# A two-layer graph attention kernel: the second layer within the next chunk, a rebuilt end, and five raw slots

**Profile.** One profiled execution on the slowest core, in us unless ns is written; L12 is line 12 of the kernel. 1 busy time (PEld: TensorE's weight loads), 2 busy tenths in 40 slices (PEclk: granted clock), 3 DMA queues, 4 the chain that ended last, 5 costly groups with the idle time before them and its releaser, 6 DMA issues.

```text
span 912.8 us, 24114 instructions; the slowest of 8 cores (900.2 to 912.8 us)
## 1 busy us (share of the span) xinstructions
PE 726.9 (80%) x10690; PEld 679.9 (74%) x10690; DVE 676.7 (74%) x1320; ACT 209.2 (23%) x365; POOL 244.2 (27%) x157
## 2 busy tenths in 40 slices
PE   7968969778788787869878787879878787878661
PEld 2768868778788777869778787869778787878661
DVE  0599668886777778676777777777677777766988
ACT  4669961011011110101011110101011011101123
POOL 0000113231332314122332413123232403223653
PEclk9999999989999999999989999999999799999976
DMA  8999999999999999999999999999999999999200
GB/s 256 338 290 303 344 341 332 322 337 299 336 323 326 342 328 343 325 330 319 331 340 323 336 326 337 328 336 326 334 344 317 335 312 337 328 334 339 106 1 23
DMA packets 44375, 279.09 MB, mean 306 GB/s; under 512 B 5232, under 2 KB 6640, under 8 KB 11760
## 3 DMA queue, kind: packets, MB, share of 16 engines
q1 hardware_dynamic: 43552, 277.43, 91.2%
q10 hardware_dynamic: 720, 0.13, 0.1%
HBM read 277.02 MB, written 0.52 MB: 304 GB/s over the span
## 4 chain that ended last, share of the span: by engine, by line
DMA 37%; DVE 29%; PE 28%; issue 4%; ACT 2%; DVEq 0%; SPq 0%; ACTq 0%
DMA raw<-adj 37%; PE psum L473 16%; DVE masks L875 13%; PE psum L550 6%; DVE late L1010 3%; DVE y L912 2%; DVE stats L887 2%; PE psum L395 2%; PE psum L515 1%; PE psum L508 1%; DVE raw L994 1%; ACT own L660 1%; PE psum L413 1%; DVE mv L890 1%; DVE late L970 1%
## 5 line engine op out<-in xcount | busy, mean ns | idle before, releaser
L473 PE MATMUL psum<-rows,masks 128*128 128x129 f16 x8192 | 535.2, 224 | 145.9 <-DVE masks L875 133.5
L473 PEld LDWEIGHTS psum<-rows,masks 128*128 128x128 bf16 x8192 | 499.3, 100 | 172.3 <-DVE masks L875 163.7
L875 DVE TENSOR_SCALAR masks<-raw,wg 128x2048 bf16<-128x2048 int32 (+1 forms) x250 | 336.4, 1354 | 125.9 <-DMA raw<-adj 108.4
L1138 POOL TENSOR_TENSOR late<-own,late 128x512 bf16<-128x512 fp8e4 x112 | 182.2, 1632 | 513.6 <-DVE late L994 513.6
L550 PE MATMUL psum<-late 128*128 128x129 f16 x1792 | 126.3, 224 | 0.9 <-DVEq L1013 0.9
L550 PEld LDWEIGHTS psum<-late 128*128 128x128 bf16 x1792 | 114.0, 100 | 2.1 <-POOL late L1138 1.3
L994 DVE SCALAR_TENSOR_TENSOR late<-es_bc,neg_ed,own 128x512 bf16<-128x512 f32 x112 | 85.1, 759 | 0.1
L1010 DVE SCALAR_TENSOR_TENSOR late<-late,factors,psum 128x387 f32<-128x387 f32 (+1 forms) x120 | 49.8, 478 | 36.3 <-PE psum L550 36.3
L660 ACT ACTIVATE own<-masks 128x2048 fp8e4<-128x2048 bf16 x32 | 59.8, 1900 | 3.4 <-DVE masks L875 3.4
L1143 POOL TENSOR_TENSOR x_sums<-x_sums,x1T 128x512 f32<-128x512 f32 x16 | 28.5, 1779 | 108.5 <-ACT x1T L687 108.5
L671 ACT ACTIVATE staged<-psum 128x258 f32<-128x258 f32 x32 | 12.0, 385 | 165.9 <-PE psum L473 165.9
(11 more groups left out here) (130 smaller groups left out, 436.6 us busy)
## 6 DMA issues: line engine op xcount, KB each, us to landing
raw<-adj SPq DMA_DIRECT2D x242, 1024.0 KB, 10.8
late<-adj SPq DMA_DIRECT2D x10, 1024.0 KB, 13.7
own<-xT SPq DMA_DIRECT2D x16, 256.0 KB, 8.2
x_in<-x SPq DMA_DIRECT2D x16, 256.0 KB, 10.7
raw<-adj SPq DMA_DIRECT2D x8, 256.0 KB, 6.4
masks<-adj SPq DMA_DIRECT2D x1, 1024.0 KB, 11.9
rows<-adj SPq DMA_DIRECT2D x1, 1024.0 KB, 14.0
out<-masks SPq DMA_DIRECT2D x1, 256.0 KB, 2.3
```

Of the source, the lines that this page charges most:

```text
L473: last = nc.tensor.matmul(psum[:, sum_bank(c, half), pair * DE:pair * DE + DW], mask[:, t * CW + i * P:t * CW + (i + 1) * P], rows[:, b * ...
L875: nc.vector.tensor_scalar(masks[:, n % MASKS, part], raw_block(n)[:, part], 0.0, mask_w[:, b:b + 1], ALU.is_gt, ALU.mult).then_inc(masks_r ...
L1138: nc.gpsimd.tensor_tensor(mask1(c, s, 1), own[:, half, c * CT + t], mask1(c, s, 0), ALU.subtract).then_inc(mask_d_ready, 1)
```

**Starting point.**

| | value |
|---|---|
| median of 3 runs | 912.27 us (912.09 to 915.02) |
| profiled execution, its own time | 915.92 us |
| its span (slowest core, core 7) | 912.8 us |
| spans of the 8 cores | 900.2 to 912.8 us |
| PE / PEld busy | 726.9 / 679.9 us (80% / 74%) |
| DVE busy | 676.7 us (74%) |
| ACT / POOL busy | 209.2 / 244.2 us (23% / 27%) |
| moved by DMA | 279.09 MB, mean 306 GB/s |
| chain that ended last | DMA 37%, DVE 29%, PE 28% |

**Reference program.**

```python
h = tanh(x @ W0 + b0);  inp = x @ W0;  e = (h @ a0)[:, 0];  valid = sum(h, axis=1) != 0
w = where(adj > 0 & valid, exp(e - max), 0)            # first layer: one score per neighbour
x1 = layernorm(x + (w / sum(w)) @ inp)
h = x1 @ W1
e = leaky_relu((h @ a1[:D])[:, None] + (h @ a1[D:])[None, :], 0.01)
att = softmax(where(adj > 0, e, -1e12), axis=1)        # second layer
out = layernorm(x1 + elu(att @ h))
```

**Modification.** All chunks from the third on run their second-layer work within the following chunk (norm at block 1, steps from block 6 to 13, flushes at 10 and 14), chunk 14 too. The maximum of the scores comes from one matmul that spreads them to all partitions and a VectorE reduction, in place of a transpose, two reductions and a second spread. The root of the variance is computed by Ln and Exp, and one table set with both is loaded. GpSimd no longer sums x1 (ScalarE accumulates each chunk's sum, TensorE the last one), nor does it do anything in the end. In the end, VectorE reads the last sums straight from PSUM; filler matmuls run on TensorE between the last steps; the own adjacency times the "d" rows is multiplied first and needs no mask, and the "c" masks with negated "d" rows are subtracted from it. What earlier chunks gave is weighted ahead of the last sums, and ScalarE does part of the last weighting and normalization. The output goes in three pieces. Raw slots are five all through, and three early ones.

```diff
...
-RAW = 4
-EARLY = 4
+RAW = 5
+EARLY = 3
...
+WARM = 20, 2, 14
+OUT_TILES = (0, 4), (4, 6), (6, 8)
...
-NORM, CENTER, TURN_X1, PROJECT, STORE_H = 3, 4, 4, 6, 7
-ED_MAX, ED_TURN, ED_TOP, ED_SPREAD, ED_SHIFT = 8, 8, (9, 10, 9), (9, 10, 9), (11, 12, 10)
-ROWS1_C, ROWS1_D = (12, 15, 11), (12, 15, 12)
-STEPS_VEC, STEPS_PE, FLUSH_VEC = (13, 14, 15, 16, 17, 18, 20, 21), (14, 15, 16, 17, 20, 21, 22, 23), (19, 24)
-FIRST_VEC, FIRST_PE, FIRST_FLUSH = (15, 16, 17, 18, 24, 25, 26, 27), (16, 17, 18, 19, 25, 26, 27, 28), (21, 30)
-SHORT_VEC = (12, 13, 14, 15)
+NORM, CENTER, TURN_X1, PROJECT, STORE_H = (3, 3, 1), (4, 4, 2), (4, 4, 2), (6, 6, 3), (7, 7, 3)
+ED_SHIFT, ROWS1_C, ROWS1_D = (12, 11, 4), (15, 12, 5), (15, 12, 6)
+STEPS_VEC = (15, 16, 17, 18, 24, 25, 26, 27), (13, 14, 15, 16, 17, 18, 19, 20), (6, 6, 7, 8, 9, 9, 10, 11)
+STEPS_PE = (16, 17, 18, 19, 25, 26, 27, 28), (14, 15, 16, 17, 18, 19, 20, 21), (7, 8, 8, 9, 11, 11, 12, 13)
+FLUSH_VEC = (21, 30), (18, 22), (10, 14)
+BEFORE_SHIFT, BEFORE_SCALE, BEFORE_ADD = 5, (11, 15), 12
...
         def step_banks(c, half):
-            return SUM_BANKS if c >= LAST - 1 and half == 1 else STEP_BANKS
+            return SUM_BANKS if c == LAST and half == 1 else STEP_BANKS
+        def ed_bank(c):
+            return sum_bank(c, 1)
         def step_place(c, half, kind, i):
             banks = step_banks(c, half)
             bank, at = (banks[kind], i * DE) if i < CT - 1 else (banks[2], kind * DE)
+            if c == LAST and kind == 0 and i == CT - 1:
+                bank = (BANK_A, BANK_B)[half]
             return psum[:, bank, at:at + DW]
...
+        LATE_WORDS = OWN * CT * 2 * DE + PAIRS * 2 * CW + CT * 2 * 2 * DE + CT * DE
+        late = sb("late", [P, LATE_WORDS], I32)
+        early = late[:, 0:EARLY * GROUP * CW].rearrange("p (s w) -> p s w", s=EARLY)
...
+        rows_neg = of_late(CT * 2 * DE // 2, F16, t=CT, n=2)
...
+                if c >= 2 and half == 0:
+                    pe.wait_ge(shift1_ready, c - 1)
...
                 pe.wait_ge(x1T_ready, c + 1)
+                nc.tensor.matmul(psum[:, ed_bank(c)], W1_sb[:, D + 1:DE].to_broadcast([P, P]), x1T[:],
+                                 start=True, stop=True).then_inc(ed_spread, 1)
...
             def begin_steps(c, half):
                 if c == 0:
                     pe.wait_ge(es_stored, half + 1)
-                if c == LAST - 1 and half == 1:
-                    pe.wait_ge(sums_staged, C * OWN)
-                elif c == LAST:
-                    pe.wait_ge(flushed, c * OWN + half - 1)
+                if c == LAST and half == 1:
+                    pe.wait_ge(y_ready, C)
+                    pe.wait_ge(shift1_ready, C)
+                    pe.wait_ge(mean_stored, 1)
                 elif c + half > 0:
                     pe.wait_ge(flushed, c * OWN + half)
...
+            def last_own(half):
                 begin_steps(LAST, half)
-                for kind in range(2):
-                    for t in range(CT):
-                        s = half * CT + t
-                        pe.wait_ge((mask_c_ready, mask_d_ready)[kind], LAST * OWN * CT + s + 1)
-                        pe.wait_ge((rows_c_ready, rows1_ready)[kind], C)
-                        last = add_kind(LAST, s, kind)
-                        if kind == 1:
-                            last.then_inc(steps_used, 1)
+                for t in range(CT):
+                    pe.wait_ge(*((rows_d_ready, t + 1) if t < CT - 1 else (rows1_ready, C)))
+                    add_last(half, 1, t, own[:, half, LAST * CT + t], rows1[:, LAST % 2, t, 1], t == 0, False)
+            def last_c(half):
+                for t in range(CT):
+                    s = half * CT + t
+                    pe.wait_ge(mask_c_ready, LAST * OWN * CT + s + 1)
+                    pe.wait_ge(rows_c_ready, LAST * CT + t + 1)
+                    last = add_last(half, 0, t, mask1(LAST, s, 0), rows1[:, LAST % 2, t, 0], t == 0, t == CT - 1)
+                last.then_inc(c_sums_done, 1)
+            def last_d(half):
+                pe.wait_ge(rows_neg_ready, 1)
+                for t in range(CT):
+                    last = add_last(half, 1, t, mask1(LAST, half * CT + t, 0), rows_neg[:, t], False, t == CT - 1)
+                last.then_inc(d_sums_done, 1)
+            def add_last(half, kind, t, mask, rows_of, first, end):
+                for i in range(CT):
+                    for part in range(2):
+                        last = nc.tensor.matmul(step_place(LAST, half, kind, i), mask[:, i * P:(i + 1) * P], rows_of[:, part, 0:DW],
+                                                start=(first and part == 0 and i in (0, CT - 1)), stop=(end and part == 1),
+                                                skip_group_check=True)
+                return last
+            def sum_last():
+                for t in range(CT):
+                    last = nc.tensor.matmul(psum[:, MEAN_BANK, D:D + 1], y[:, t], ones[:, 0:1], start=(t == 0), stop=(t == CT - 1))
+                last.then_inc(x1_last_summed, 1)
+            def keep_clock(matmuls):
+                for _ in range(matmuls):
+                    nc.tensor.matmul(psum[:, STEP_BANKS[0]], rows[:, 0, 0, 0:P], rows[:, 0:2, :, 0:P],
+                                     start=True, stop=True, skip_group_check=True)
...
-            for s in range(CT):
-                add_step(LAST - 1, s)
+            pe.wait_ge(flushed, LAST * OWN)
+            keep_clock(WARM[0])
             turn_x1(LAST)
-            add_step(LAST - 1, CT)
+            sum_last()
+            keep_clock(WARM[1])
             project(LAST)
-            add_step(LAST - 1, CT + 1)
-            turn_ed(LAST)
-            add_step(LAST - 1, CT + 2)
-            spread_ed(LAST)
-            add_step(LAST - 1, CT + 3)
-            last_half(0)
             spread_mean()
-            last_half(1)
+            keep_clock(WARM[2])
+            last_own(0)
+            last_own(1)
+            last_c(0)
+            last_d(0)
+            last_c(1)
+            last_d(1)
...
+                if n == 1:
+                    act.wait_ge(eps_ready, 1)
                 act.wait_ge(var_ready, n)
-                nc.scalar.activation(std[:, tiles], var[:, tiles], ACT.Sqrt).then_inc(std_ready, 1)
+                nc.scalar.activation(log_var[:, tiles], mv[:, tiles, 1], ACT.Ln, bias=eps[:]).then_inc(log_var_ready, 1)
+                act.wait_ge(log_var_ready, n)
+                nc.scalar.activation(rstd[:, tiles], log_var[:, tiles], ACT.Exp, scale=-0.5).then_inc(rstd_ready, 1)
...
-                nc.scalar.activation(x1T[:], psum[:, BANK_A], ACT.Copy).then_inc(x1T_ready, 1)
+                if c < LAST:
+                    nc.scalar.activation(x1T[:], psum[:, BANK_A], ACT.Copy, accum_out=x1_tot[:, c:c + 1]).then_inc(x1T_ready, 1)
+                else:
+                    nc.scalar.activation(x1T[:], psum[:, BANK_A], ACT.Copy).then_inc(x1T_ready, 1)
...
+                    last.then_inc(factors_ready, 1)
                 act.wait_ge(exp1_done, c + 1)
                 for t in range(CT):
                     last = nc.scalar.activation(rows1[:, c % 2, t, 1, 0, 0:D], h[:, t, 0:D], ACT.Copy,
                                                 scale=weights1[:, c % 2, 1, t:t + 1])
-                last.then_inc(high1_ready, 1)
+                    if c == LAST:
+                        last.then_inc(high1_ready, 1)
...
+            def rows1_high_c():
+                for t in range(CT):
+                    nc.scalar.activation(rows1[:, LAST % 2, t, 0, 0, 0:D], h[:, t, 0:D], ACT.Copy,
+                                         scale=weights1[:, LAST % 2, 0, t:t + 1]).then_inc(high_c_ready, 1)
+            def shares(n):
+                act.wait_ge(ends_shifted, n + 1)
+                for kind, power in enumerate((u_lo[:, n], u_hi[:, n])):
+                    last = nc.scalar.activation(al_be[:, n, :, kind], power, ACT.Exp, scale=(1.0, -1.0)[kind])
+                last.then_inc(ends_exp, 1)
+            def scale_before(half):
+                if half == 0:
+                    act.wait_ge(ends_exp, 1)
+                act.wait_ge(flushed, (LAST - 1) * OWN + half + 1)
+                for t in range(CT):
+                    part = acc[:, half, t, 0, 0:DW]
+                    last = nc.scalar.activation(part, part, ACT.Copy, scale=al_be[:, 0, half * CT + t, 0:1])
+                last.then_inc(acc_scaled, 1)
             high(0)
             high(1)
...
-            for part in (stage_sums, norm_root, store_x1, store_h, rows1_high):
+                if n == LAST * B + BEFORE_SHIFT:
+                    shares(0)
+                for half in range(OWN):
+                    if n == LAST * B + BEFORE_SCALE[half]:
+                        scale_before(half)
+            for part in (norm_root, store_x1, store_h, rows1_high):
                 part(LAST)
-            act.wait_ge(x1_summed, C + 1)
```

(207 more changed lines are left out.)

190 lines of the change are left out of this document (67 added, 123 removed).

**Estimate beforehand.** The prediction took the body to be bound by its transfers, with a serial end after 850 us. Terms 2 + 15 + 3 = 20 us off 912.3 gave about 892, leaned to 891 us, with a range of 881 to 901.

**After the run.** Faster: a run takes 0.99% less time than it did.

The changed kernel takes 903.99 us (median of 5, 903.7 to 907.67) against 914.62 us (median of 5) for the kernel before: a ratio of 0.9901, with a 95% interval of 0.9876 to 0.9926. It is faster by 1%, 10.6 us, where 21 were forecast.

A forecast was written before the change was run, and what follows sets the result against it.

The forecast's parts named there:

- The end: Serial end after 850 us, where most of the effect lies: last sums some 15 us earlier, about 3 us less behind them.
- own masks that stand ahead of the last adjacency masks: In the end, some 3 us of masks go into the body with the second layer's leftovers of chunk 14.
- what follows: Behind the last sums, 16.4 us shorten by about 3 us: weighting ahead of the first half's ELU, no table loads.
- its terms behind the mask: Flushes 3.3 us, sums of y 3.1, own masks beside GpSimd 3, no wait for difference masks 3.
- the sums of y: In the end, 4.25 us beside GpSimd where the same work took 1.14 us before: 3.1 us back.
- four own masks: In the end, each four take 4.42 us beside GpSimd's products; a third of each goes, another 3 us back.
- chunk 14's flushes out of the end: Two flushes of 1.66 us, 3.3 us, go from the end into the body.
- no wait for GpSimd's difference masks: TensorE's last sums, ending at 896.4, no longer wait for these masks, which vanish: an estimate of 3 us more.
- The filler matmuls: They keep up the clock, so the forecast leaned a little lower, to 891 us from about 892.
- The body: Bound by its transfers; bringing weak stretches to the strong ones gains 1% to 3% of a few, 2 us in all.
- The fifth slot: A fifth raw slot can at most bring the body's weak stretches to the strong ones: 2 us in all.
- The strongest way to the other side: Eight squeezed second-layer steps per chunk stall masks and transfers by 2 us in each of 13 chunks: about 917 us.

**Why the prediction was wrong, and what it had right.**

**What happened.** The kernel became 10.6 us faster (903.99 against 914.62 us), not 21. The main cause of the gain is the rebuilt end: the stretch behind the last adjacency mask fell from 57.3 to 37.3 us (means of the cores). Of these 20.0 us, 10.8 were given back ahead of it: the transfers ended 4.3 us later, and the last mask came 10.3 us behind the last transfer where it was 3.8 us. The main causes of this loss are a pause in the transfers at the change from eight slots to five, and second-layer work moved forward so abruptly that one chunk carries too much of it. With the change of slots one block later and the work moved forward gradually, the last mask came 1.6 us later than before the change and not 10.8 (in the fastest of four runs).

**The end: right in kind, sized too small.** The prediction took 15 us off the way to the last second-layer sums, 3 of them for own masks that stand ahead of the last adjacency masks, and 3 us off what follows. Read on the slowest core of each, the last sums end 23.6 us behind the last mask where they ended 40.6 us behind it (17 us, where its terms behind the mask come to 12), and what follows takes 13.6 us where it took 16.4 (3 us). The named items are there: the sums of y (x plus the chunk's weighted sum) at 1.13 us for 4.25 with GpSimd idle, four own masks at 2.73 us for 4.42, chunk 14's flushes out of the end, no wait for GpSimd's difference masks. No run put them back one by one, so their shares are read from the traces. The Trainium skill ("GPSIMD Engine Reference", section 1, Specifications) says that GpSimd shares its SBUF interfaces with VectorE, with contention for VectorE instructions that have two SBUF inputs or run in a 2-port mode. The sums of y before the change have both inputs in SBUF, and their 4.25 us beside GpSimd for 1.14 us without it agree. It does not reach every instruction alike: of the block masks on core 0 after the change, the 92 that overlap GpSimd's work took 1.28 us as a rule, as they do alone, and 15 of them 2.12 us.

**The filler matmuls: right in kind, sized too small.** The prediction leaned 1 us lower for them. Without them the stretch behind the last mask took 2.8 us more, and the kernel 907.69 us (3.7 us more by the medians, 1.6 by the ratios to the kernel before): after TensorE's gap of 4.8 us ahead of turning the last rows the granted clock was 0.71 to 0.75 over some 19 us (core 3), a mean of stretches at 1.2 and at 2.4 GHz, while it is 1.00, which is 2.4 GHz, with them (core 0). The kernel before had 0.50 from 876 to 881 us and 0.59 from 881 to 890. The last sums came 4.0 us later without fillers, which is most of what the prediction's terms lacked. The Trainium skill ("TensorE: Matmul & The Clock Gate", Part 1) states that the default is the throttled clock and that activity releases it; the two traces agree.

**The body: the step that failed.** The prediction let the body gain 2 us from the fifth slot, and counted 3 us for own masks no longer standing ahead of the last adjacency masks. In its sum it charged nothing for carrying the moved second-layer work. The last mask came 10.8 us later instead, and the runs showed three things:

- A hole in the transfers. With five slots the rotation changes at block 24 onto the slot that block 22 just took, and nothing is issued from 89.4 to 104.2 us (core 0). With the change of rotation one block later, and nothing else altered, the kernel took 899.83 us: 4.2 us less, clear of the noise. The slot arithmetic stood in the code, and the prediction did not work it out.
- The catch-up. From chunk 2 on the steps run earlier, so chunk 3 carries all steps of chunk 2 besides the last ones of chunk 1: it takes 59.9 us in place of 50.5, with the DMA share of the 70 us around it at 0.92 where it was 1.00 (core 0). With the steps moved forward by one block per chunk from chunk 2 to 8, chunk 3 took 50.0 us and the kernel 900.58, a gain that lies within the noise. With the later rotation as well it took 897.04 us, 7.0 less than as changed, and the transfers ended at 841.6 us in its fastest run, 4.8 ahead of the kernel before.
- The lag. The last mask is 6.5 us further behind the last transfer than before, and it stayed so when both losses of transfers were mended (10.2 us). In the middle chunks no cost shows (chunks 4 to 14 take 51.2 us each, 51.5 before). With three quarters of chunk 14's second-layer products left out the lag fell by 2.3 us and the kernel took 901.85 us, so these products are about a third of it. With four slots in place of five, both without the hole, it was about 2 us shorter, though the last mask came no earlier: that part of the lag is transfers that end earlier. How the rest divides within VectorE's order of work is open.

**The fifth slot.** The prediction gave it 2 us. With four slots and all else of the change the kernel took 900.92 us; with five and no hole 899.83, a difference of 1.1 us inside the intervals. The transfers do end 3.9 us earlier with five, but the lag is about 2 us longer: here the slot let transfers run ahead, and did not speed up who consumes them. As changed, with the hole, the fifth slot costs 3 us by the medians (903.99 against 900.92), with intervals that just touch.

**The strongest way to the other side** was that the squeezed steps stall the transfers by 2 us in each of 13 chunks. A loss of transfers is there, but in one chunk alone, where two chunks' steps meet; the steady chunks did not lengthen. Its price was too high as well: it took 1.05 us for 8 matmuls from the end of the kernel before, where the granted clock was 0.57 (895 to 897 us), while the 16 matmuls of a step took 1.09 us beside the last blocks of the changed kernel, at 1.00 (core 0, 859 to 861 us).

**What to carry to other kernels.**

When a serial end is shortened by moving work into a body bound by transfers, sum three stretches apart: the last transfer, the last consumer's lag behind it, and the rest; work moved in under full transfers was free here only until the last one landed. When a schedule shifts by a chunk, look for the one chunk that carries both the old and the new share, and shift gradually. When the number of slots changes, write down for each block at the change of rotation which block it must wait for.

**What the runs showed that had not been expected.**

The body can hold a DMA share of 0.99 to 1.01 (338 to 348 GB/s) while the chunk then in it takes 54.5 us in place of 51.2 (core 0, with the later rotation and the gradual steps together): full transfers do not prove that the consumers keep up, since the slots hide a one-time slip. And the chain that ended last can turn while the transfers stay full: before it was 37% DMA, after 4% DMA and 43% TensorE, at a DMA share of 0.99 and 1.00 in 250 to 400 us (core 0).

```profile
PE 43%; DVE 36%; POOL 8%; issue 5%; DMA 4%; ACT 3%; DVEq 0%; ACTq 0%; SPq 0%
```
